# Clock-keeping matmuls removed between the depooled sum and the first token pick of a cross-attention and mixture-of-experts kernel

### What does this kernel compute?

```python
def _L0_xattn_ref(embeds, patch_embeds, patch_lens, W_in, b_in, g_res, g_init):
    h = rmsnorm(embeds, g_res)
    h = jnp.einsum('bld,ed->ble', h, W_in) + b_in
    h_patch = rmsnorm(patch_embeds, g_init)
    return _hnet_depool(h, h_patch, patch_lens)   # decaying scan over patches, gathered per token, + h

def _L0_ffn_ref(x, Wr, Wg, Wu, Wd):
    logits = jnp.einsum('td,ed->te', xt, Wr)
    scores = jax.nn.softmax(logits, axis=-1)
    k_scores, k_ids = jax.lax.top_k(scores, K)
    k_w = k_scores / (k_scores.sum(axis=-1, keepdims=True) + eps)
    combine = jnp.sum(jax.nn.one_hot(k_ids, E, dtype=x.dtype) * k_w[..., None], axis=1)
    g = jnp.einsum('td,efd->etf', xt, Wg)
    u = jnp.einsum('td,efd->etf', xt, Wu)
    h = jax.nn.relu(g) * u
    out_e = jnp.einsum('etf,edf->etd', h, Wd)
    out = jnp.einsum('te,etd->td', combine, out_e)

x = x + _L0_xattn_ref(_layernorm(x, axis=-1), ctx_2048, mask_BxS2_if0, W_in, b_in, g_res, g_init)
x = x + _L0_ffn_ref(_layernorm(x, axis=-1), Wr, Wg, Wu, Wd)
```

### Which lines change?

All four counts of keep_clock matmuls, which were 2 (before the transposes of x1), 3 (behind the logits), 2 (between the two rank products) and 4 (before the first pick), become 0. Nothing else changes.

```diff
-WARM = (2, 3, 2, 4)
+WARM = (0, 0, 0, 0)
```

### What does the profiler show before the change?

How to read it: one execution, slowest core, us unless ns; L and a number is a source line. 1 busy time by engine, 2 the same in 40 slices (tenths; PEclk the granted TensorE clock), 3 DMA queues, 4 the chain that set the end, 5 groups by cost and what they waited for, 6 DMA issues and landing times.

```text
span 106.6 us, 2536 instructions
## 1 busy us (share of the span) xinstructions
PE 94.3 (88%) x842; PEld 89.0 (83%) x842; DVE 57.8 (54%) x180; ACT 42.0 (39%) x122; POOL 60.2 (56%) x75
## 2 busy tenths in 40 slices
PE   0448999989899879999999999999999999999750
PEld 0428897847799769999999999999999999999650
DVE  5677859979795213377733455532222222344891
ACT  3168642249974204332213332233333333343820
POOL 7647940184060777777777777777777333321510
PEclk9999999855899999999999999999999999999998
DMA  2891999913505354899998779987777761009105
GB/s 66 246 359 36 289 424 393 426 51 106 118 2 195 69 208 114 212 317 389 269 324 332 214 152 207 370 264 241 233 222 228 220 218 43 22 22 349 45 0 197
DMA packets 7941, 21.84 MB, mean 205 GB/s; under 512 B 1542, under 2 KB 2442, under 8 KB 7801
## 3 DMA queue, kind: packets, MB, share of 16 engines
q1 hardware_dynamic: 6009, 18.72, 50.7%
q0 software_dynamic: 1344, 2.50, 10.9%
q10 hardware_dynamic: 576, 0.46, 1.4%
HBM read 18.53 MB, written 3.41 MB: 206 GB/s over the span
## 4 chain that ended last, share of the span: by engine, by line
PE 60%; DMA 14%; DVE 9%; POOL 5%; ACT 4%; issue 4%; DVEq 0%; ACTq 0%; POOLq 0%
PE ps_g L993 17%; PE ps_u L1002 17%; PE ps_out L1018 15%; DMA decay<-decays 5%; PE ps_x L976 4%; DMA y_back<-y_d 3%; DMA tok<-tok_d,get_at 3%; PE ps_u L920 3%; PE ps_out L980 2%; DMA y_d<-y_sb,put_at 2%; ACT xr L534 2%; POOL ctx_rms L384 2%; POOL rstd L392 2%; DVE x_h L618 2%; DVE stats L563 2%
## 5 line engine op out<-in xcount | busy, mean ns | idle before, releaser
L425 POOL DMA_INDIRECT y_d<-y_sb,put_at x20 | 20.1, 1004 | 11.9 <-ACT y_sb L520 7.3
L418 POOL DMA_INDIRECT tok<-tok_d,get_at x21 | 21.2, 1008 | 9.4 <-issue 5.8
L993 PE MATMUL ps_g<-tok_t,w_ring 128*128 128x128 f32 x184 | 24.6, 276 | 0.8 <-DVE tok_t L669 0.8
L1018 PE MATMUL ps_out<-wd_all,hid_t 128*128 (+1 forms) x184 | 24.4, 276 | 0.5 <-ACT y_sb L520 0.5
L669 DVE COPY tok_t<-ps_out 128x128 f32<-128x128 f32 x21 | 6.1, 292 | 33.7 <-PE ps_out L980 33.7
L1002 PE MATMUL ps_u<-tok_t,w_ring 128*128 128x128 f32 x184 | 24.3, 275 | 0.0
L993 PEld LDWEIGHTS ps_g<-tok_t,w_ring 128*128 128x128 f32 x184 | 22.4, 192 | 1.3 <-DVE tok_t L669 1.1
L1018 PEld LDWEIGHTS ps_out<-wd_all,hid_t 128*128 128x128 f32 x184 | 22.4, 192 | 0.6 <-DVE hid_t L746 0.6
L1002 PEld LDWEIGHTS ps_u<-tok_t,w_ring 128*128 128x128 f32 x184 | 22.4, 192 | 0.0
L499 ACT ACTIVATE relu_g<-ps_g 128x512 f32<-128x512 f32 x23 | 13.7, 596 | 17.8 <-PE ps_g L993 17.8
L746 DVE TENSOR_TENSOR hid_t<-relu_g,ps_u 128x512 f32<-128x512 f32 x23 | 15.6, 679 | 2.9 <-PE ps_u L1002 2.9
(11 more groups left out here) (153 smaller groups left out, 119.1 us busy)
## 6 DMA issues: line engine op xcount, KB each, us to landing
w_ring<-w_gate_up SPq DMA_DIRECT2D x23, 512.0 KB, 4.8
wd_all<-w_down SPq DMA_DIRECT2D x1, 2048.0 KB, 7.8
ctx_sb<-ctx_rows SPq DMA_DIRECT2D x2, 512.0 KB, 5.7
y_d<-zeros SPq DMA_DIRECT2D x4, 256.0 KB, 5.6
y_back<-y_d SPq DMA_DIRECT2D x2, 512.0 KB, 4.0
x_sb<-x_rows SPq DMA_DIRECT2D x2, 256.0 KB, 6.7
tok_d<-xr SPq DMA_DIRECT2D x2, 256.0 KB, 3.2
tok<-tok_d,get_at POOLq DMA_INDIRECT x21, 5.4
```

Source lines behind the costliest of these rows:

```text
L418: nc.gpsimd.indirect_dma_start(out=tok[:, j, :], out_offset=None, in_=tok_d, in_offset=bass.IndirectOffsetOnAxis(ap=get_at[:, j:j + 1], ax ...
L425: nc.gpsimd.indirect_dma_start(out=y_d, out_offset=bass.IndirectOffsetOnAxis(ap=put_at[:, j:j + 1], axis=0), in_=y_sb[:, j, :], in_offset= ...
L993: last = nc.tensor.matmul(ps_g[j % 2][:, c * P:(c + 1) * P], w_ring[:, j % RING, c * P:(c + 1) * P], tok_t[:, j % 3, :], start=True, stop= ...
L1018: last = nc.tensor.matmul(ps_out[1][:, 0:D], hid_t[:, j % 2, c * P:(c + 1) * P], wd[:, c * D:(c + 1) * D], start=(c == 0), stop=(c == FC - 1))
```

### How fast was the old version?

| | |
|---|---|
| median of 3 runs | 108.83 us (108.09 to 109.18) |
| profiled execution | 108.37 us, span 106.6 us |
| TensorE busy | 94.3 us (88% of the span) |
| VectorE / ScalarE / GpSimd busy | 57.8 / 42.0 / 60.2 us |
| chain that ended last, TensorE's share | 60% |
| of it, the keep_clock matmuls (L920) | 2.6% |
| mean granted TensorE clock | 0.965 of full |

### Faster or slower?

The kernel now needs 1.2% more time.

The changed kernel took 109.02 us (median of 20 executions, 108.32 to 110.14), beside 109.09 us (median of 20, 107.54 to 111.98) for the kernel before in the same runs. The ratio of the comparable executions is 1.0119, 95% interval 1.0091 to 1.0147: a small loss. The ratio compares only executions near each kernel's fastest, so it leaves out more of the kernel before, which spreads wider. Of all executions of this first comparison the medians don't show the loss, and the mean of the kernel before is the higher one, 109.44 against 109.20 us, because seven of its 20 took 110.25 us or more and none of the changed kernel's did. In a second comparison the medians were 109.27 (12 executions) and 108.60 us (17), ratio 1.0101, interval 1.0057 to 1.0146.

The account below looks back on a forecast made before the run. TensorE bounds the gate/up/down stage from about 39 us; before the gather, a chain over VectorE, rank matmuls and first pick. Minus 0.5 us (early rise) against plus 0.8 (late, likelier) gave a 0.4 us loss: 109.2 us, range 108.1 to 110.5.

Parts of the forecast that it names:

- two outcomes: At the first pick: clock rises at 27.5 us anyway, minus 0.5 us, or at about 31 us, plus 0.8, held somewhat likelier.
- The seven matmuls before the last group: Before the transposes, behind the logits, between rank products: five end before the next operand; two delay by at most 0.1 us.
- able to start 0.8 us earlier: First pick, starting at 25.78 us: its first halves of pick_slot and xr are ready earlier, so the last four matmuls hold it.
- The late rise: Clock back at about 31 us: pick ends unchanged, first gate and up matmuls lose 1.0 us, gather about 0.8 us later.
- The other outcome: At the first pick: clock rises at the same moment, early pick keeps its 0.6 us: 108.2 us; faster by over 1%: 0.08.

### Why the prediction held

The main cause: without the four matmuls in front of the first pick, TensorE's low clock lasts longer in most executions. The clock is at 0.50 of full (1.2 GHz) for 10.1 to 10.3 us in 19 of 32 executions of the changed kernel, and in 1 of 36 of the kernel before; and 10 of those 36, but none of the changed kernel's, have it low for the least time, 3.4 to 4.9 us. With those four matmuls alone put back the kernel took 108.31 us beside 108.62 for the kernel before (ratio 0.9978, 0.991 to 1.0045); with only those four taken out, 109.55 us (1.0123, 1.0027 to 1.0219). Pairs of traces in which the clock fell at nearly the same moment show it most plainly, one trace for each: it fell at 20.6 to 20.7 us and rose at 27.5 us in the kernel before, at 30.8 us in the changed one; and it fell near 20.15 us and rose at 27.0 us with two of the four matmuls left, at 30.4 us with none of the four.

- A small loss around 109.2 us was forecast, as one of two outcomes weighed against each other. Medians of 109.02 and 109.27 us lie beside it. The direction rests on the ratios, 1.012 and 1.010, and on the second comparison, where the medians are 0.67 us apart; in the first the medians are nearly equal, 109.02 and 109.09 us, and the mean of the kernel before is 0.24 us the higher. The size is less well met: on 108.83 us, the time given for the kernel before, the ratios make 1.3 and 1.1 us, some three times the 0.4 us forecast, and fall among the losses of over 1%, which had a chance of 0.32. The 0.4 us was a mean of two outcomes, so it is partly luck that the medians are so near.
- The seven matmuls before the last group were said to hide in waits, but for 0.1 us. With them out and the last four in, the time stayed within the interval given above, and no difference of a tenth showed.
- The pick was said to be able to start 0.8 us earlier and, if the clock rises late, to end where it did. In the trace it started at 24.82 instead of 25.78 us (0.22 us of that came from earlier stages) and ended at 28.6 us in both kernels.
- The late rise was put at about 31 us, a moment that no row of the trace before gives, with 1.0 us lost in the first gate and up matmuls and the gather 0.8 us late. It came at 30.8 us, the eight gate matmuls took 2.04 instead of 1.16 us, and the gather started at 35.31 instead of 34.40 us. The end was 0.99 us late, and 1.2 us with the lead of that execution: nothing was given back.
- The other outcome, an early rise with an early pick and 108.2 us, didn't come. In the changed kernel's execution with the shorter low stretch, the clock fell at 21.55 us and rose at 28.4 us (fall 20.7 and rise 27.5 us in the kernel before), and the pick ended at 28.75 us, no earlier than before; the median of such executions is 108.8 us. Where two of the four matmuls stayed and the pick ended at 27.74 us, a gather that took 4.90 us to land held TensorE for 1.01 us and the median was 108.39 beside 108.62 us (ratio 1.0017, 0.9972 to 1.0062). That the early pick is worth its time wasn't shown in any run.
- What the reasoning lacked: it took the 6.8 us of low clock in the one trace for the kernel before as such, and the moment of the fall as fixed. Ten of 36 executions have less low clock and a median of 107.7 us, so the change also loses those. No trace here shows one of these ten; that in them the matmuls bring the clock back even sooner is argued from the mean clock alone. And 13 of the 32 executions of the changed kernel kept to 6.8 to 7.5 us of low clock without the matmuls. Weighted by the shares, the medians of the levels (107.7, 108.8 and 111.5 us before, 108.8 and 109.5 us after) give the kernel before 108.6 us and the changed kernel 109.2 us: 0.6 us, as the medians of the second comparison, and half of what the ratios say.

The spread within a level isn't explained by the clock and stays open: the kernel before took 107.6 to 110.1 us at 0.964 to 0.968, with 12 of 25 executions at 109.35 us or more, and the changed kernel 108.3 to 109.0 us at 0.965 to 0.968. It is wider than the loss.

### What carries over to other kernels?

In this kernel the matmuls that keep the clock were worth something right in front of dense work, and nothing measurable in the gaps between short products: four of eleven did all that could be measured, and two of those four were enough to avoid the longest low stretch in ten executions. That it is the unbroken stretch with the work behind them that counts is argued from the traces; no run moved the same four matmuls to another place. Before taking such work out, ask what runs right behind it and at what clock, not only whether it delays the next instruction. And compare the mean granted clock of many executions: a single trace showed one of three levels. Where one kernel spreads wider than the other, give medians, means and the ratio side by side: here they don't agree on the size of the loss.

### What did the runs show of the hardware?

- The clock fell while TensorE was recorded busy: in the kernel before it was busy 2.94 us of the 3 us from 17 to 20, and the clock went to 0.50 before 21 us. Most instructions there were transposes and products of eight columns. Being recorded as busy didn't keep the clock up. Nor did the first five microseconds, with 0.93 us of work, lower it: the granted clock stood at 1.00.
- The moment of the fall isn't tied to the program. The changed kernel's clock fell at 20.6 us in one execution and at 21.55 us in another, with the stages within 0.4 us of each other. The Trainium skill, "TensorE: Matmul & The Clock Gate", Part 1, What's actually happening, says that the window in which the monitor judges activity is free-running and doesn't reset when a kernel starts. The two traces are in keeping with that: the clock fell 0.95 us apart and stayed low for 10.2 us in one and 6.8 us in the other, of the same kernel.
- The idle end of the span shows the same. In the kernel before the clock fell at 106.0 us, with TensorE idle since 103.3 us; in the changed kernel's first trace it was idle from 104.3 us to the end at 107.6 us, and the clock didn't fall.
- The Trainium skill, same page and section, calls the throttled state the default. The trace differs: the first stretch of the kernel before, nearly without matmuls, is at 1.00.
- The levels of the mean granted clock are discrete: of 96 executions with a recorded clock, none lies between 0.953 and 0.962 or between 0.968 and 0.977.
